# Turned queries behind the score loop, query rows ahead of key blocks, in a two-layer decoder kernel

## The edit

The query rows of a group are copied ahead of the key blocks on ScalarE, and the last key blocks are copied in two halves, at steps 20 and 21. The last context groups come at steps 21, 25 and 27 in place of 21, 22 and 25. The exponential of `Wtab` moves from step 23 to step 16, its mask on GpSimd ahead of the second pair of value blocks. The mean scores come in two halves, at steps 29 and 31. The turned queries leave the loop for banks 4 and 0 behind it; their residue is made by a TensorE product of the high part with a negated identity, accumulated into the same bank and copied out by ScalarE. Filler products go from 9 and 18 to 0 and 11.

```diff
         PRE_ORDER = [(l, kind) for l in range(2) for kind in ("k", 0, 1)]
-        KEYS_AT, PRE_AT, QROWS_AT = (3, 11, 19), (10, 14, 18, 21, 22, 25), (26, 29)
-        COLUMNS_AT, ROWS_AT, MEAN_AT = (7, 9), (15, 17), 27
+        KEYS_AT, PRE_AT = (3, 11, 19), (10, 14, 18, 21, 25, 27)
+        COLUMNS_AT, ROWS_AT, MEAN_AT = (7, 9), (15, 17), (29, 31)
+        Q_BANK = (4, 0)
         bda = bd[:, :].rearrange("p (i j n) -> p i j n", i=4, j=4)
...
         St = sb("St", [P, 2, D])
         Um = sb("Um", [P, D])
         w128 = lamc[:, 2:3]
+        neg_ident = sb("neg_ident", [P, P])
         sq = xn_tm[:, :, :].rearrange("p (b c) d -> p b (c d)", b=B)
...
             def q_rows(b):
+                pe.wait_ge(s("mx"), B * G * CB - 2 + b)
                 for j in range(CB):
-                    i = mm(ps[:, 6, j * P:(j + 1) * P], xnchunk(CB * b + j), w("a_q"), start=True, stop=True)
+                    i = mm(ps[:, Q_BANK[b], j * P:(j + 1) * P], xnchunk(CB * b + j), w("a_q"), start=(j == 0), stop=False,
+                           skip_group_check=True)
                 i.then_inc(s("a_qt_ps"), 1)
+
+            def q_residue(b):
+
+                pe.wait_ge(s("a_qth"), b + 1)
+                mm(ps[:, Q_BANK[b], :], neg_ident[:, :], Qh[:, b, :].bitcast(F32), start=False, stop=True,
+                   skip_group_check=True).then_inc(s("a_qt_ps"), 1)
             def a_keys(m):
...
                     pe.wait_ge(s("a_qp"), m + 2)
                     next(pre)
                     groups += 1
-                elif n == MEAN_AT:
+                elif n in MEAN_AT:
+                    h = MEAN_AT.index(n)
                     pe.wait_ge(s("a_bd"), 2 * G)
                     pe.wait_ge(s("kbar"), B)
-                    for c in range(NT):
-                        i = mm(ps[:, 7, c * H:(c + 1) * H], xchunk(c, QT), kbarbd[:, c // CB, :], start=True, stop=True)
+                    for c in range(CB * h, CB * h + CB):
+                        i = mm(ps[:, 7, c * H:(c + 1) * H], xchunk(c, QT), kbarbd[:, h, :], start=True, stop=True)
                     i.then_inc(s("mean_ps"), 1)
-                elif n in QROWS_AT:
-                    b = QROWS_AT.index(n)
-                    if b == 0:
-                        pe.wait_ge(s("a_qp"), B * G)
-                        pe.wait_ge(s("pre"), 6)
-                    else:
-                        pe.wait_ge(s("a_qtl"), b)
-                    q_rows(b)
             pe.wait_ge(s("in_cst"), 16)
             pe.wait_ge(s("in_rows"), 16)
-            pe.wait_ge(s("mx"), B * G * CB - 2)
-            keep_warm(9, 5)
+            pe.wait_ge(s("filled"), 4)
+            pe.wait_ge(s("pre"), 6)
+            q_rows(0)
+            q_rows(1)
             pe.wait_ge(s("m"), 1)
-            pe.wait_ge(s("a_qtl"), B)
             for c in range(CB):
                 i = tr(ps[0:32, 6, c * P:(c + 1) * P], Mx[:, c, :, :].rearrange("p b h -> p (b h)"), ident)
             i.then_inc(s("mT_ps"), 1)
+            q_residue(0)
+            q_residue(1)
             for b in range(B):
                 for c in range(CB):
...
                 for c in range(CB):
                     mm(ps[:, 2, 256 + b:257 + b], V_tm[:, CB * b + c, :], inv_s[:, 0:1], start=(c == 0), stop=False)
                 mm(ps[:, 2, 256 + b:257 + b], row("a_bv")[0:1, :], ones[0:1, 0:1], start=False, stop=True).then_inc(s("vm_ps"), 1)
-            keep_warm(18, 5)
+            keep_warm(11, 5)
             pe.wait_ge(s("ones_r"), 1)
+            pe.wait_ge(s("a_qtl"), B)
             for b in range(B):
                 pe.wait_ge(s("diag"), b + 1)
                 mm(ps[:, b, :], ones_r[:, :], diag[b], start=True, stop=True).then_inc(s("ib_ps"), 1)
...
                 m = n // CB
                 if n % 4 == 0 and m + 1 < B * G:
                     query_rows(m + 1)
-                elif n in KEYS_AT:
+                elif n in KEYS_AT[:2]:
                     key_blocks(1 + KEYS_AT.index(n))
                 elif n in COLUMNS_AT:
                     key_columns(COLUMNS_AT.index(n))
...
                     value_rows(ROWS_AT.index(n))
                 elif n in PRE_AT:
                     next(pre)
-                elif n in QROWS_AT:
-                    b = QROWS_AT.index(n)
-                    act.wait_ge(s("a_qt_ps"), b + 1)
-                    A(Qh[:, b, :], ps[:, 6, :], ACT.Copy).then_inc(s("a_qth"), 1)
+                if n in (20, 21):
+                    key_blocks(3, (n - 20,))
                 if n == 5:
                     act.wait_ge(s("in_ctx"), 16 * 9)
...
                     A(rpow[:, :], trow, ACT.Exp, scale=lamc[:, 1:2]).then_inc(s("tabs"), 1)
                     A(kpow[:, :], lamr[:, :], ACT.Exp, scale=ncol).then_inc(s("tabs"), 1)
                     A(w128, lamc[:, 1:2], ACT.Exp, scale=float(P)).then_inc(s("tabs"), 1)
-                if n == 23:
+                if n == 16:
                     act.wait_ge(s("gap"), 1)
                     A(Wtab[:, :, :], Wtab[:, :, :], ACT.Exp, scale=-1.0).then_inc(s("wexp"), 1)
+            def q_copy(dst, b, k, sem):
+
+                act.wait_ge(s("a_qt_ps"), k + 1)
+                A(dst[:, b, :], ps[:, Q_BANK[b], :], ACT.Copy).then_inc(s(sem), 1)
+
+            act.wait_ge(s("a_qp"), B * G)
+            q_copy(Qh, 0, 0, "a_qth")
             act.wait_ge(s("mT_ps"), 1)
             A(MT[:, 0, :], ps[0:32, 6, :], ACT.Copy).then_inc(s("mT"), 1)
+            q_copy(Qh, 1, 1, "a_qth")
+            q_copy(Ql, 0, 2, "a_qtl")
+            q_copy(Ql, 1, 3, "a_qtl")
             act.wait_ge(s("in_last"), 16 * 2)
             A(mixc[:, :], colsb[:, COL["maa_k"]:COL["maa_k"] + 4], ACT.Copy, scale=-1.0, bias=1.0).then_inc(s("mixc"), 1)
             act.wait_ge(s("mixc"), 1)
...
                 V.tensor_reduce(Mx[:, j, b, 4 * g:4 * g + 4],
                                 ps[:, pair:pair + 2, :].rearrange("p v (h n) -> p (v h) n", n=NS),
                                 AXX, ALU.max).then_inc(s("mx"), 1)
-                if n - 2 in QROWS_AT:
-                    q = QROWS_AT.index(n - 2)
-                    dve.wait_ge(s("a_qth"), q + 1)
-                    V.tensor_tensor(Ql[:, q, :], ps[:, 6, :], Qh[:, q, :].bitcast(F32), ALU.subtract).then_inc(s("a_qtl"), 1)
             dve.wait_ge(s("in_cst"), 16)
             dve.wait_ge(s("mx"), 4 * NT)
-            dve.wait_ge(s("mean_ps"), 1)
+            dve.wait_ge(s("mean_ps"), 2)
             V.tensor_tensor(Mx[:, :, :, :], Mx[:, :, :, :],
                             ps[:, 7, 0:NT * H].rearrange("p (b c h) -> p c b h", b=B, c=CB), ALU.subtract).then_inc(s("m"), 1)
             dve.wait_ge(s("mT"), 1)
...
                 Gp.memset(indT[:, 4 * NC:KP].bitcast(F32), 0.0)
                 Gp.memset(Kbd[:, :, :, 4 * NC:KP], 0.0).then_inc(s("x_init"), 1)
-            def value_blocks(l):
-
-                for b in range(B):
+            def value_blocks(l, bs=(0, 1)):
+
+                for b in bs:
                     pool.wait_ge(s("pre"), 3 * l + 2 + b)
                     v = Vst[0:CW, l, b, :, :]
                     Gp.tensor_tensor(v, v, row(f"x{l}_bv")[0:CW].unsqueeze(1).broadcast_to([CW, 3, P]), ALU.add).then_inc(s("vb"), 1)
...
             Gp.tensor_copy(ones_r[:, :], ones[0:32, :]).then_inc(s("ones_r"), 1)
             pool.wait_ge(s("in_ctx"), 16 * 9)
             repeat_context()
+            Gp.tensor_scalar(neg_ident[:, :], ident, -1.0, None, ALU.mult).then_inc(s("filled"), 1)
             prepare_blocks()
             pool.wait_ge(s("in_rows"), 16)
             pool.wait_ge(s("in_first"), 16 * 2)
...
                              lamr[:, ::HD].unsqueeze(2).broadcast_to([P, H, P]), ALU.mult).then_inc(s("gap"), 1)
             with_bias(0, "a_bo")
             value_blocks(0)
-            value_blocks(1)
             pool.wait_ge(s("wexp"), 1)
             Gp.tensor_tensor(Wtab[:, :, :], Wtab[:, :, :], causal.unsqueeze(1).broadcast_to([P, H, P]),
                              ALU.mult).then_inc(s("wmask"), 1)
+            value_blocks(1)
             inv_std(1)
             pool.wait_ge(s("x_mx"), 2)
             with_bias(1, "x0_bo")
```

## What the kernel has to compute

```python
Q, K, V = proj(Wq, bq), proj(Wk, bk), proj(Wv, bv)
K_sample = K[:, :, sample_idx, :]                                # 256 sampled keys
scores_sample = einsum('bhsd,bhud->bhsu', Q, K_sample) / scale
M = scores_sample.max(axis=-1) - scores_sample.mean(axis=-1)
_, top_idx = top_k(M, u)                                         # 31 of 512 queries per head
Q_reduce = take_along_axis(Q, top_idx[..., None], axis=2)
attn_probs = softmax(einsum('bhud,bhsd->bhus', Q_reduce, K) / scale, axis=-1)
out = V.mean(axis=2), with attn_probs @ V set at top_idx
```

## The kernel as it stood

| | us |
|---|---|
| time, median of 3 | 369.97 |
| the profiled execution's own time | 370.06 |
| its span in the profile | 368.3 |
| TensorE busy | 335.1 (91%) |
| VectorE busy | 261.0 (71%) |
| ScalarE busy | 150.0 (41%) |
| GpSimd busy | 65.7 (18%) |

### Its profile

One profiled execution on the slowest core, in us unless ns is written; L12 is line 12 of the kernel. 1 busy time (PEld: TensorE's weight loads), 2 busy tenths in 40 slices (PEclk: granted clock), 3 DMA queues, 4 the chain that ended last, 5 costly groups with the idle time before them and its releaser, 6 DMA issues.

```text
span 368.3 us, 5640 instructions
## 1 busy us (share of the span) xinstructions
PE 335.1 (91%) x2107; PEld 198.4 (54%) x2107; DVE 261.0 (71%) x684; ACT 150.0 (41%) x299; POOL 65.7 (18%) x83
## 2 busy tenths in 40 slices
PE   8878878988999999989999998999999999989991
PEld 3644756635764353345446865655553533436991
DVE  5479957897766561965986737688778525797887
ACT  0596661303532356236341033322231554269940
POOL 5207427000012500011000101000013000175311
PEclk9999969989999999999999999999999999999998
DMA  6710000000000000000000003000000000000010
GB/s 233 266 50 1 2 0 2 0 0 2 0 2 29 0 2 0 3 0 0 3 0 2 0 2 115 2 2 3 0 2 0 0 2 2 1 1 0 3 30 28
DMA packets 5230, 7.25 MB, mean 20 GB/s; under 512 B 1363, under 2 KB 4051, under 8 KB 5075
## 3 DMA queue, kind: packets, MB, share of 16 engines
q1 hardware_dynamic: 5203, 6.89, 5.5%
HBM read 6.36 MB, written 0.52 MB: 19 GB/s over the span
## 4 chain that ended last, share of the span: by engine, by line
PE 61%; DVE 15%; ACT 3%; issue 2%; POOL 1%; DVEq 0%; ACTq 0%
PE ps L624 4%; PE ps L785 4%; PE ps L787 4%; PE ps L810 4%; PE ps L1030 3%; PE ps L605 3%; PE ps L637 3%; PE ps L330 3%; PE ps L878 3%; PE ps L902 2%; PE ps L1005 2%; PE ps L644 2%; PE ps L541 2%; PE ps L1023 2%; DVE st L1434 2%
## 5 line engine op out<-in xcount | busy, mean ns | idle before, releaser
L330 PE MATMUL ps<-half 128*128 128x512 bf16 x163 | 45.4, 410 | 1.1 <-POOL xnT L2007 1.1
L1503 DVE TENSOR_REDUCE Mx<-ps 128x4 f32<-128x1024 f32 x32 | 37.3, 1218 | 10.7 <-PE ps L457 10.7
L1973 POOL TENSOR_TENSOR rstd<-veps,half 128x4 f32<-128x4 f32 x10 | 10.3, 1028 | 174.1 <-DVE veps L1442 174.1
L1590 DVE TENSOR_REDUCE mxp<-ps 128x8 f32<-128x616 f32 x32 | 24.7, 797 | 13.5 <-PE ps L605 13.5
L330 PEld LDWEIGHTS ps<-half 128*128 128x128 bf16 x163 | 16.9, 109 | 22.8 <-issue 11.8
L1100 ACT ACTIVATE xnT<-ps 128x512 f32<-128x512 f32 x12 | 7.2, 597 | 46.4 <-PE ps L336 46.4
L457 PE MATMUL ps<-bd,Qp 128*128 128x512 f32 x64 | 22.9, 452 | 3.0 <-DVE Mx L1503 2.0
L605 PE MATMUL ps<-Kbd,Qh_f 32*128 32x308 f32 x128 | 22.1, 456 | 0.8 <-DVE mxp L1590 0.6
L624 PE MATMUL ps<-Qh_f,Kbd 32*103 32x512 f32 x96 | 22.3, 624 | 0.3
L1816 DVE TENSOR_TENSOR big<-ps,Wtab 128x512 f32<-128x512 f32 x32 | 19.8, 681 | 1.2 <-PE ps L878 1.2
L1284 ACT ACTIVATE aux<-ps 103x512 f32<-103x512 f32 x32 | 16.8, 599 | 9.1 <-PE ps L625 9.1
(11 more groups left out here) (341 smaller groups left out, 731.2 us busy)
## 6 DMA issues: line engine op xcount, KB each, us to landing
wm_sb<-wm_dram SPq DMA_DIRECT2D x1, 1728.0 KB, 7.5
wm_sb<-w_dram SPq DMA_DIRECT2D x2, 512.0 KB, 4.1
cst<-consts_dram SPq DMA_DIRECT2D x1, 576.0 KB, 5.1
x_tm<-x_dram SPq DMA_DIRECT2D x2, 256.0 KB, 3.3
rowsb<-rows_dram SPq DMA_DIRECT2D x1, 512.0 KB, 6.0
wb_sb<-wb_dram SPq DMA_DIRECT2D x1, 512.0 KB
wr_sb<-wr_dram SPq DMA_DIRECT2D x1, 320.0 KB, 6.8
wa_sb<-wa_dram SPq DMA_DIRECT2D x1, 256.0 KB, 3.5
```

The costliest lines, as they stand in the source:

```text
L330: mm(ps[:, bank, 0:cols], const16[:, 0:P], const16[:, 0:cols], start=True, stop=True)
L1503: V.tensor_reduce(Mx[:, j, b, 4 * g:4 * g + 4], ps[:, pair:pair + 2, :].rearrange("p v (h n) -> p (v h) n", n=NS), AXX, ALU.max).then_inc( ...
L1590: V.tensor_reduce(mxp[:, b, j, 64 * u:64 * u + 64:HD].rearrange("p (v h) -> p v h", v=2), ps[:, bank:bank + 2, 0:4 * NC].rearrange("p v (h ...
```

## Forecast, written ahead of the run

VectorE's maxima were taken to set the loop's pace; 2.31 + 2.08 + 1.02 + 1.20 = 6.6 us gained, about 0.5 given back, so 370.0 - 6.1 = 363.9 us, range 361.7 to 366.8.

## On the chip

Faster: a run takes 2.4% less time than it did.

The kernel after takes 361.44 us, the median of four runs (361.39 to 361.54); the kernel before took 370.23 us in the runs beside it. The ratio is 0.976, with an interval of 0.973 to 0.979. The forecast was 363.9 us, between 361.7 and 366.8. The profiled execution took 361.39 us, with a span of 359.6 us.

A forecast was written before the change was run, and what follows sets the result against it.

The forecast's parts named there:

- three waits, of 2.31, 2.08 and 1.02 us: VectorE's missed time before maxima, two in the loop's last third, one near its end; most or all forecast to go.
- the residues of 1.20 us: Two turned-query residues of about 0.60 us on VectorE, the second directly on the chain before the ranking; forecast to go.
- gave back about 0.5 us: Allowance for a key half and context copy ahead of the last query rows, and the second turned product, 1.16 us.
- the 1.02 us: Wait of a maximum near the loop's end, put down to the turned queries' residue on VectorE; forecast to go.
- The strongest way to a slower time: Fewer fillers around the ranking let TensorE's clock fall, selected attention runs slower, about 372 us; slower given 0.04.
- both large waits: VectorE's 2.31 and 2.08 us in the loop's last third, put down to ScalarE copying key blocks before query rows.
- everything behind the ranking is a chain that moves up whole: Everything behind was forecast to be a chain of waits that moves up whole, with no separate size.

## Review

### Why the prediction was partly right and its size too small

The forecast was 363.9 us, 6.1 below a kernel before of 370.0, with 361.7 as the lower end of its range; the kernel after took 361.44, 8.8 below the 370.23 measured beside it. The cause of the gain is in the main the one that was forecast. VectorE's 32 maxima set the length of the sampled-score loop, and TensorE, running its program in order, had kept it waiting, because ScalarE had not yet emptied a bank or copied the next query rows, or because side products stood ahead of the scores. The waits inside the loop fell from 6.83 to 0.53 us (6.30), and two residues of 0.60 us each left VectorE (1.20), one of them straight from the chain of waits. With 0.15 us of small gaps that is 7.65 us, the whole shortening of the loop from 46.46 to 38.81 us, out of 8.7 us of span.

- The forecast took three waits, of 2.31, 2.08 and 1.02 us, and the residues of 1.20 us as gone: 6.6 us. All of that came.
- It gave back about 0.5 us for two things: a key half and a context copy that still stand ahead of the last query rows on ScalarE, and the second turned product. The first cost the wait of 0.53 us that remained; the turned products, 2.05 us, lay under the last two maxima and cost nothing.
- The step that failed is the sum: it left out the loop's three short waits, without a reason. They are these, in the timeline of the kernel before, with the products of TensorE that stand ahead of them:

```profile
56.53 1.23 DVE L1503 TENSOR_REDUCE Mx<-ps 128x4 f32<-128x1024 f32 x1 [0.28 <-PE ps L457]
...
56.70 1.13 PE L408 MATMUL ps<-wa_sb,xnT 128*128 128x128 f32 x8 [0.20 <-ACT Vst L1189]
...
58.13 1.85 PE L484 MATMUL ps<-kbarbd,big 128*128 128x16 f32 x16
58.32 1.23 DVE L1503 TENSOR_REDUCE Mx<-ps 128x4 f32<-128x1024 f32 x1 [0.56 <-PE ps L457]
...
59.83 1.17 PE L457 MATMUL ps<-bd,Qp 128*128 128x512 f32 x4
...
64.10 2.35 DVE L1503 TENSOR_REDUCE Mx<-ps 128x4 f32<-128x1024 f32 x2 [0.58 <-PE ps L457]
```

They are 1.42 us together, and all are gone in the kernel after. Ahead of the first stands a context product (55.13 us), ahead of the second the first turned product (L408, 56.70 us), ahead of the third the second turned product.
- One wait was counted rightly for a wrong reason. The forecast put the 1.02 us down to the residue for which the second turned product waits 1.45 us. But that product starts at 62.45 us, and the maximum that missed 1.02 us had started at 60.57. Ahead of it stands the block of the means (L484, 1.85 us), behind the first turned product; the wait for the residue belongs to the 0.58 us. The turned queries were worth more than forecast all the same: moved behind the loop alone, in the kernel before, they took it from 370.25 to 365.88 us and the loop down by 3.04 us, where the forecast had 1.02 + 1.20 = 2.22. Two waits were left there, of 0.23 us behind a context product and of 0.35 us behind the block of the means; that the moved context steps and the halves of the means took these away was not tried by itself.
- The strongest way to a slower time was said to be that with fewer fillers TensorE's clock falls around the ranking. In the profiled execution of the kernel after it did not fall there, and the way from the ranking to the first selected query shortened by 0.46 us (15.77 to 15.31), which the forecast did not count. In the kernel before, the clock was 0.56 from 78.6 to 82.1 us, and the ten fillers ahead of the selection held the chain of waits:

```profile
78.72 3.75 PE ps L330 x10
```

In the kernel after the same ten took 2.33 us at full clock, and VectorE's one-hot rows, 2.74 us, are on the chain in their place. That the change made this difference is not shown. With eight fillers put into TensorE's wait of 2.24 us, and all else as in the kernel before (368.61 us), the way was 15.32 us too: there the clock had fallen earlier, from 71.4 to 74.8 us, and was full again for the ten. With the turned queries moved alone and eleven fillers inside the ranking, as in the kernel after, it fell at 71.9 us and the eleven took 4.24 us in place of 2.55; with four in the kernel after (362.96 us) it fell at 66.3 us, ahead of the first of them, and the first selected query came 1.85 us later than with eleven. So a fall near the ranking can cost what the forecast feared in kind, if not in size, but what sets it off stays open.
- A wrong attribution did not change the sum: the forecast put both large waits down to ScalarE's order. With that order alone put into the kernel before (query rows ahead of the last key blocks, these in halves, the exponential earlier) it took 366.98 us, and one of the two waits stayed, at 1.99 us, since the context product of step 22 must wait for the bank that ScalarE empties for step 21. With the old context steps put back into the kernel after (365.42 us, part of it a slower clock ahead of the edit), it was 2.08 us; with the key blocks put back ahead of the query rows there (362.92 us), the other, 2.21 us. Each part cures one wait and both are needed: putting back one costs 1.70 or 2.21 us of loop, while the kernel that lacks both, and the split means and the earlier exponential, is 4.61 us behind.
- A part of both large waits was TensorE's clock, 0.72 from 44 to 56 us in the kernel before: with eight fillers in the first wait the clock there was full, and the two waits were 1.43 us shorter and 2.96 us long. The clock of the kernel before fell at 47.6 us, at the end of TensorE's wait of 2.24 us, and was full again at 54.4 us, with TensorE at work. The Trainium skill, page "TensorE: Matmul & The Clock Gate", section "What's actually happening", says that the default state is the throttled one and that activity releases it; the fall at the end of the wait, and the full clock where fillers stood in it, agree. The falls at 66.3, 71.4 and 71.9 us came while TensorE was at work on value means or fillers, and the runs do not explain them.
- That everything behind the ranking is a chain that moves up whole held: the first selected query and the first residual addition both came 8.33 us earlier.

So the 8.7 us of span are 7.65 in the loop, 0.46 behind the ranking, 0.23 because the first maximum began earlier (20.28 against 20.51; it lay between 20.12 and 20.71 in the kernels whose clock was full up to there, so the runs do not show this as an effect of the change) and 0.36 at one place far behind, told below. Of the 2.6 us that the forecast of 6.1 lacks, 1.42 are the short waits, and the rest are the 0.46, 0.36 and 0.23 us and the small gaps. What was not tried alone: the halves of the means and the earlier exponential.

### What to carry to other kernels

Where one engine paces a loop and an in-order engine feeds it, add up all of the pacing engine's waits, the short ones too, and ask of each which in-order product stands ahead of the one that is missed. Two products that share a bank at adjoining steps make the second wait for the copy between them and for all that stands ahead of that copy; spread them and put the copy that releases the feeder ahead of copies that nothing needs yet. A wait of TensorE can cost more than its length when its clock falls with it (here 1.43 us over two waits), so compare the granted clock of the stretch before counting products at their usual duration. And before a fall of the clock is put down to an edit, look whether it began ahead of the first instruction that the edit touched.

### What the runs showed that had not been expected

The time goes with the mean granted clock from execution to execution. Of the 27 executions of the kernel before that ran beside the experiments, nine took 368.64 to 369.22 us, eight of them at a mean clock of 0.990 or 0.991; sixteen took 370.0 to 371.0 at 0.980 to 0.986, and two 371.7 at 0.977. The kernel after took 361.39 to 361.54 at 0.991 to 0.997. Its median is 8.8 us below that of the kernel before, but 7.2 us below the lowest execution of it: at a like clock the change is worth some 7.1 to 7.7 us, and the rest of the 8.8 goes with the clock.

The same section of the Trainium skill, page "TensorE: Matmul & The Clock Gate", says that the clock's watch does not restart with a kernel, so that where it changes varies from run to run. The runs agree that the program does not fix the place: the clock fell at 66.3 us in the kernel with four fillers and not in the kernel after, whose TensorE programs are the same up to there, and from 10 to 16 us it was 0.72 in one kernel, ahead of all that was edited, and full in the kernel after.

One residual addition of VectorE near 314 us began 0.40 us after it could in the kernel before, a piece that the chain calls issue (the engine waited for nothing that the profile shows), and 0.04 us after in the kernel after. In the kernel before:

```profile
313.60 0.40 issue
```

It was 0.40 us in the three kernels whose VectorE makes the two residues, and 0.04 us in the five whose VectorE does not. What in the shorter program removes it is not shown.
